# An audio tower on one core: the third layer's bias rows set up by GpSimd and ScalarE, and the order of all engines drawn up anew

## The chip, the cores and the metric

The kernel runs on one core of a Trainium2 chip. The metric is the device time of one execution in microseconds. The program is written engine by engine: TensorE (PE: matmul, with PEld for its weight loads), VectorE (DVE), ScalarE (ACT), GpSimd (POOL) and SyncE (SP, which only issues transfers here) each have an instruction list of their own, run it in order, and wait for each other by semaphores.

## The reference

A convolution with normalization, an attention and a mixture of six experts over 32 sequences of 750 tokens with 64 channels, cut to what matters:

```python
y = depthwise_conv(x, w, stride 2, 5 taps) + b            # (32, 375, 64)
h = prelu((y - mean(y)) * rsqrt(var(y) + 1e-3) * gamma + beta)   # mean, var of a sequence
n = layernorm(h)
q, k, v = split(n @ W_qkv + b_qkv);  q -= mean(q);  k -= mean(k)
k2 = l2_normalize(k*k / (sum(k*k) + 1e-7), over tokens)
q2 = l2_normalize(q*q / (sum(q*q) + 1e-7), over channels)
h = h + (v + q2 @ (k2^T v) / sqrt(N)) @ W_out + b_out
f = layernorm(h)
p = softmax(relu(f @ router_w1 + b) @ router_w2 + b);  top_w, top_i = top_k(p, 2)
g = softmax(top_w)                                        # gates of the two best experts
out = h + sum over the two best e of
      g_e * (relu(relu(f @ w1[e] + b1[e]) @ w2[e] + b2[e]) @ w3[e] + b3[e])
```

## The kernel before

The 32 sequences are worked on in 16 pairs, with the two sequences' 64 channels stacked on 128 partitions; the 375 tokens are three tiles of 125. The work on a pair is cut into six stages, and step `s` works on stage 0 of pair `s`, stage 1 of pair `s - 1`, up to stage 5 (the store) of pair `s - 5`. So there are 21 steps: six written out at the start (`begun` marks what is done once, in step 0), ten in a loop of two, five written out at the end. In a step each engine has one fixed list of instructions that mixes the stages; this list is what the change draws up anew. Buffers are double (`slot`).

Stage 0 is the convolution (ScalarE's tap L761, VectorE's taps L947 to L974), the statistics (L982, L989), the batch norm with a power on GpSimd (L453), and the first layer norm's sum (L1150) behind ScalarE's square (L846). Stage 1 is the layer norm and attention, stage 2 the second layer norm and router, stages 3 and 4 the experts. The gates of a pair go to DRAM and come back spread over the partitions (`spread_gates`, `gb`).

What is done once, in step 0: the weights `W_v` and `W_out` are multiplied (TensorE L574, L575; the copies of the result L995, L996), weights and biases are centred and split into a high and a low half-precision part (`stack_hi` on ScalarE L826, `stack_lo` on GpSimd L456). And the third layer's bias rows are laid: the third product adds `b3` and the second layer's biases through a matrix of 128 rows, one for each gate, in high and low parts. For it VectorE copies `b2` and the identity into place in 21 small instructions (L1111, L1113), reduces rows of the identity (L1101, L1102, L1115, L1119), TensorE multiplies (L710, L712), and VectorE spreads, rounds and adds (L1206 to L1211).

The loads of the weights are issued by SyncE, one behind the other, and count in one semaphore `s_w`; each that uses a weight waits for all of them:

```python
for dst, src in weight_loads:
    sp.dma_start(dst, src).then_inc(s_w, 16)
load(1, 1)                       # x of the second pair
...
pe.wait_ge(s_w, 16 * len(weight_loads))   # TensorE, ahead of L574
```

Names: `bx`, `bk`, `bt`, `bl`, `bs`, `bh` are PSUM banks; `bn` holds the batch norm's columns; `hl1`, `l1` are the first layer norm's halves before and behind the transpose; in rows of the trace the digits of names are left out (`b` is `b3`, `w` is `w2` or `w3`, `b_parts` is `b3_parts`).

Of the kernel before, what the change touches and what calls it, by code (L numbers as in the profile page):

```python
# [6 lines left out]
F16 = mybir.dt.float16  # L7
# [4 lines left out]
EPS_BATCH = 1e-3  # L12
# [26 lines left out]
def audio_tower(nc, x, w, const, out, E, H, RH, TAPS):  # L39
# [23 lines left out]
    with ExitStack() as ctx:  # L63
# [6 lines left out]
        def sem(name):  # L70
# [26 lines left out]
        b3_in = sb("b3_in", [E, C])  # L97
# [7 lines left out]
        b3_high = sb("b3_high", [128, NT, 2, C], F16)  # L105
        b3_parts = sb("b3_parts", [128, NT, 2, C], F16)
# [78 lines left out]
        B3 = Chain(sem("third_bias"), "rows parts chosen mixed spread high parted")  # L185
# [82 lines left out]
        RECIP_SUM = Done(sem("recip_sum"))  # L268
# [20 lines left out]
        GATE_PARTS_TURNED = Done(sem("gate_parts_turned"))  # L289
# [11 lines left out]
        EXPERT1_RELU_21 = Done(sem("expert1_relu_21"))  # L301
# [21 lines left out]
            (kv_row[:, 0:C], w["b_k"]), (rank_in[:, :], const["rank"]), (b3_in[:, :], w["b3"][0:E]),  # L323
            (wr2_in[:, :], w["wr2"]), (w2[:, :, :], w["w2"]),
            (w3[:, :, :], w["w3"]),
        ]
        FILLS = 23
# [35 lines left out]
        def _(sp):  # L363
# [12 lines left out]
            for dst, src in weight_loads:  # L376
                sp.dma_start(dst, src).then_inc(s_w, 16)
            load(1, 1)

            def step(s, slot, at_work):  # L380
# [7 lines left out]
                if on4:  # L388
                    sp.wait_ge(gates_out[slot], moved(p4, slot, 1))
                    for half in range(2):  # L390
                        of = half
                        sp.dma_start(gb[half * C:(half + 1) * C, slot, :, 1, :, :].rearrange("p j n t -> p j (n t)"),
                                     by_expert[slot, 1, of::2, :].unsqueeze(0).to_broadcast([C, J, T])
                                     ).then_inc(gates_in[slot][1], 16)

                    for half in range(2):
                        of = half
                        sp.dma_start(gb[half * C:(half + 1) * C, slot, :, 0, :, :].rearrange("p j n t -> p j (n t)"),
                                     by_expert[slot, 0, of::2, :].unsqueeze(0).to_broadcast([C, J, T])
                                     ).then_inc(gates_in[slot][0], 16)  # L400
                if begun:
                    sp.wait_ge(SET.sem, SET.at("low_bias", 0))
                    sp.dma_start(kv_bias[1:2, :, :], kv_lo[:, :, :]).then_inc(s_b, 16)
# [5 lines left out]
                if on3:  # L409
                    sp.wait_ge(GATES_COPIED.sem, GATES_COPIED.at(p3))  # L410
                    sp.dma_start(spread[1 - slot].rearrange("b e t -> (b e) t"), gateT[G:ROWS, 1 - slot, :]).then_inc(gates_out[1 - slot], 16)

# [6 lines left out]
        def _(pool):  # L419
            pool.wait_ge(s_fill, FILLS)  # L420

            def step(s, slot, at_work):
                begun, on0, on1, on2, on3, on4, on5 = at_work
                p0, p1, p2, p3, p4, p5 = s, s - 1, s - 2, s - 3, s - 4, s - 5
                if on2:
                    pool.wait_ge(Q_CLAMPED.sem, Q_CLAMPED.at(p2))
                    nc.gpsimd.tensor_tensor(at[:, 1, :], at[:, 0, :], minus_half[0:TP, :], ALU.pow).then_inc(Q_RLEN.sem, 1)  # L427
# [16 lines left out]
                if on2:  # L444
# [5 lines left out]
                                            ALU.subtract).then_inc(LOW2.sem, 1)  # L450
                if on0:
                    pool.wait_ge(BN_VAR_EPS.sem, BN_VAR_EPS.at(p0))
                    nc.gpsimd.tensor_tensor(bn[:, slot, 5:6], bn[:, slot, 4:5], minus_half[:, 0:1], ALU.pow).then_inc(BN_RSTD.sem, 1)  # L453
                if begun:
                    pool.wait_ge(SET.sem, SET.at("high", 0))
                    nc.gpsimd.tensor_tensor(stack_lo[:, :], stack[:, :], stack_hi[:, :], ALU.subtract  # L456
                                            ).then_inc(SET.sem, 1)
                if on1:
# [3 lines left out]

                    pool.wait_ge(H_PLUS_V.sem, H_PLUS_V.at(p1))
                    nc.gpsimd.tensor_tensor(hvb[:, 1 - slot, :, :], hv[:, 1 - slot, :, :], b_wide[:, :, :], ALU.add)  # L464

                    pool.wait_ge(K_CLAMPED.sem, K_CLAMPED.at(p1))
                    nc.gpsimd.tensor_tensor(kn[:, 1:2], kn[:, 0:1], minus_half[:, 0:1], ALU.pow).then_inc(K_RLEN.sem, 1)
# [4 lines left out]
        def _(pe):  # L472
            pe.wait_ge(s_c, 32)

            def step(s, slot, at_work):
# [33 lines left out]
                if on4:  # L509
# [5 lines left out]
                    if worked(p4):  # L515
                        pe.wait_ge(GATED_10.sem, GATED_10.at(p4))
                    nc.tensor.matmul(bh[0][:, 0:T], w2[:, 2, :], e1[:, slot, 2, 0 * NT:1 * NT, :],  # L517
                                     start=True, stop=True).then_inc(EXPERT2_PRODUCT_20.sem, 1)
                if on1:
# [13 lines left out]
                if on3:  # L533
                    if worked(p3 - 1):
# [4 lines left out]
                                     l2[:, 1 - slot, 0 * NT:1 * NT, :], start=False, stop=True).then_inc(EXPERT1_PRODUCT_00.sem, 1)  # L539
                if on1:  # L540
# [13 lines left out]
                    if opening(p1):  # L554
                        pe.wait_ge(B3.sem, B3.at("parted", 0))
# [15 lines left out]
                if begun:  # L571
                    pe.wait_ge(s_w, 16 * len(weight_loads))
                    pe.wait_ge(s_fill, FILLS)
                    nc.tensor.matmul(bh[0][:, 0:C], wvT, wout, start=True, stop=True)  # L574
                    nc.tensor.matmul(bh[1][0:1, 0:C], bv, wout, start=True, stop=True).then_inc(SET.sem, 1)  # L575
                if on4:
                    pe.wait_ge(GATED_21.sem, GATED_21.at(p4))
                    for j in range(J):
# [19 lines left out]
                if begun:  # L598
                    pe.wait_ge(SET.sem, SET.at("vwc", 0))
                    nc.tensor.matmul(bt[:, 0:1], centre, bq, start=True, stop=True).then_inc(SET.sem, 1)  # L600
# [7 lines left out]
                if on0:  # L608
                    pe.wait_ge(BN_VAR_C.sem, BN_VAR_C.at(p0))
                    nc.tensor.matmul(bs[:, BN0 + 1:BN0 + 2], average, bn[:, slot, 3:4], start=True, stop=True).then_inc(BN_VAR.sem, 1)  # L610
                if on3:
                    nc.tensor.matmul(bh[1][:, 0:T], stack_hi[:, E0 + 2 * 128:E0 + 3 * 128],
                                     l2[:, 1 - slot, 1 * NT:2 * NT, :], start=True, stop=False)
                    nc.tensor.matmul(bh[1][:, 0:T], stack_lo[:, E0 + 2 * 128:E0 + 3 * 128],
                                     l2[:, 1 - slot, 1 * NT:2 * NT, :], start=False, stop=True).then_inc(EXPERT1_PRODUCT_21.sem, 1)
# [22 lines left out]
                if on3:  # L638
                    pe.wait_ge(GATES_LOW.sem, GATES_LOW.at(p3))
                    nc.tensor.transpose(bl[:, 0:TP], gate_parts[:, 1 - slot, :], ident16[0:TP, 0:TP]).then_inc(GATE_PARTS_TURNED.sem, 1)  # L640
# [13 lines left out]
                if begun:  # L654
                    pe.wait_ge(SET.sem, SET.at("mean", 0))
                    nc.tensor.matmul(bh[0][:, 0:C + 1], ones[:, :], b_mix[:, :], start=True, stop=True).then_inc(BOUT.sem, 1)
# [7 lines left out]
                if on2:  # L664
                    if worked(p2 - 1):
                        pe.wait_ge(EXPERT1_RELU_21.sem, EXPERT1_RELU_21.at(p2 - 1))
# [41 lines left out]
                if begun:  # L708
                    pe.wait_ge(B3.sem, B3.at("parts", 0))
                    nc.tensor.matmul(bk[0][:, 0:C], b3_of[:, :], b3[:, :], start=True, stop=False)  # L710
                    for j in range(J):
# [567 lines left out]
```

## Time and profile before

| | |
|---|---|
| median of 3 runs | 349.24 us (348.65 to 350.32) |
| the profiled execution | 347.89 us, its span 346.1 us |
| TensorE busy | 302.2 us (87%) |
| VectorE busy | 278.2 us (80%) |
| ScalarE busy | 231.6 us (67%) |
| GpSimd busy | 173.9 us (50%) |
| DMA | 29.02 MB, 84 GB/s in the mean |

The span is the time from the first to the last event of the profiled execution. "Busy" is the time in which an engine works on an instruction; an engine can be busy for less than the span and still set it, in the stretches where the others wait for it.

### The profile page before, as it was taken

What the parts mean: (1) busy time and instruction counts of PE and PEld (TensorE: products, weight loads), DVE (VectorE), ACT (ScalarE), POOL (GpSimd) and SP (SyncE); (2) the same over time, 40 slices, a digit from 0 to 9 for tenths busy, and PEclk for the clock granted to TensorE, in tenths of its full rate; (3) what the DMA queues carried; (4) which work ended last, traced back from release to release, by engine and by line L of the source; (5) the groups of instructions that cost most, each with busy time, mean ns of one, the idle gap of its engine ahead of it and who ended that gap; (6) DMA issues with size and microseconds to landing.
All of it is one profiled execution on the core that took longest, in us unless ns stands there. A gap on an engine that the chain in (4) does not pass through costs nothing.

```text
span 346.1 us, 6652 instructions
## 1 busy us (share of the span) xinstructions
PE 302.2 (87%) x2096; PEld 206.1 (60%) x2096; DVE 278.2 (80%) x989; ACT 231.6 (67%) x536; POOL 173.9 (50%) x181
## 2 busy tenths in 40 slices
PE   1316667869999999999999999999999999998883
PEld 1215555747585858585858585858585857564341
DVE  6696638678989898989898989898989898765731
ACT  3234364579797979797979797979797978564320
POOL 0022364457575756565656565656565656553000
PEclk9999986689999999999999999999999999999999
DMA  4311000025352626272617261726162633425250
GB/s 109 81 39 34 17 2 0 2 66 116 73 131 64 143 68 137 48 157 61 141 42 160 58 144 44 158 51 151 44 158 46 156 87 71 100 59 131 70 116 22
DMA packets 43897, 29.02 MB, mean 84 GB/s; under 512 B 26888, under 2 KB 43880, under 8 KB 43880
## 3 DMA queue, kind: packets, MB, share of 16 engines
q1 hardware_dynamic: 43736, 28.80, 36.5%
q8 instruction: 8, 0.13, 0.2%
q14 instruction: 9, 0.07, 0.1%
q10 hardware_dynamic: 144, 0.01, 0.0%
HBM read 25.44 MB, written 3.36 MB: 83 GB/s over the span
## 4 chain that ended last, share of the span: by engine, by line
PE 75%; DVE 10%; ACT 5%; DMA 3%; issue 2%; POOL 2%; SPq 1%; DVEq 0%; ACTq 0%; POOLq 0%
PE bt L580 9%; PE bx L684 4%; PE bs L678 4%; PE bh L531 3%; PE bs L691 3%; PE bh L490 3%; PE bt L717 3%; PE bs L651 3%; PE bh L517 3%; PE bh L498 3%; PE bs L634 3%; PE bh L512 2%; PE bh L706 2%; DMA gb<-spread_gates 2%; PE bx L505 2%
## 5 line engine op out<-in xcount | busy, mean ns | idle before, releaser
L453 POOL TENSOR_TENSOR bn<-bn,minus_half 128x1 f32<-128x1 f32 x16 | 9.0, 561 | 55.0 <-DVE bn L1024 55.0
L580 PE MATMUL bt<-e2g,w 128*64 128x375 f32 x192 | 33.8, 486 | 1.2 <-DVE e2g L952 1.1
L449 POOL TENSOR_TENSOR hl<-t,hl 125x384 f16<-125x384 f32 x16 | 19.5, 1220 | 27.6 <-ACT hl L780 27.6
L427 POOL TENSOR_TENSOR at<-at,minus_half 125x6 f32<-125x6 f32 x16 | 21.3, 1333 | 19.5 <-DVE at L1124 19.5
L430 POOL TENSOR_TENSOR ln<-ln,minus_half 125x6 f32<-125x6 f32 x16 | 21.3, 1331 | 12.3 <-DVE ln L1156 12.3
L446 POOL TENSOR_TENSOR ln<-ln,minus_half 125x6 f32<-125x6 f32 x16 | 21.3, 1329 | 8.5 <-DVE ln L938 8.4
L580 PEld LDWEIGHTS bt<-e2g,w 128*64 128x64 f32 x192 | 12.3, 135 | 17.7 <-issue 15.1
L433 POOL TENSOR_TENSOR h<-hvb,att 125x384 f32<-125x384 f32 x16 | 18.7, 1166 | 7.9 <-DVE att L1189 7.9
L798 ACT ACTIVATE e_out<-bt 128x375 f32<-128x375 f32 x16 | 7.7, 484 | 21.9 <-PE bt L583 21.9
L822 ACT ACTIVATE yn<-y,bn 128x375 f32<-128x375 f32 x16 | 14.5, 903 | 11.6 <-DVE bn L1043 11.5
L742 ACT ACTIVATE xT<-bx 128x375 f32<-128x375 f32 x16 | 13.6, 851 | 10.4 <-PE bx L483 9.5
L684 PE MATMUL bx<-centre_f,h 128*125 128x130 f32 x96 | 16.8, 318 | 3.5 <-DVE h L1081 3.4
L460 POOL TENSOR_TENSOR hv<-hc,v 125x384 f32<-125x384 f32 x16 | 14.9, 932 | 5.5 <-ACT v L810 3.9
L678 PEld LDWEIGHTS bs<-batches,q 128*125 128x125 f32 x96 | 12.9, 205 | 6.4 <-issue 6.4
L464 POOL TENSOR_TENSOR hvb<-hv,b_wide 125x384 f32<-125x384 f32 x16 | 16.0, 1000 | 1.3
L1047 DVE TENSOR_TENSOR y_out<-bt,y_out 125x384 f32<-125x384 f32 x16 | 8.9, 558 | 9.4 <-PE bt L644 8.8
L684 PEld LDWEIGHTS bx<-centre_f,h 128*125 128x125 f32 x96 | 13.7, 213 | 3.9 <-DVE h L1081 3.9
L717 PEld LDWEIGHTS bt<-kvn,q 128*125 128x125 f32 x96 | 11.9, 187 | 6.9 <-ACT kvn L857 6.9
L436 POOL TENSOR_TENSOR hl<-t,hl 125x384 f16<-125x384 f32 x16 | 15.0, 935 | 1.6 <-ACT hl L747 1.6
L678 PE MATMUL bs<-batches,q 128*125 128x64 f32 x96 | 14.7, 294 | 1.2 <-DVE kn L1040 1.2
L947 DVE SCALAR_TENSOR_TENSOR y<-xT,cols,y 128x375 f32<-128x375 f32 x16 | 9.7, 604 | 6.9 <-ACT y L761 6.9
L717 PE MATMUL bt<-kvn,q 128*125 128x132 f32 x96 | 14.1, 284 | 1.1 <-ACT kvn L857 1.1
(256 smaller groups left out, 1095.5 us busy)
## 6 DMA issues: line engine op xcount, KB each, us to landing
gb<-spread_gates SPq DMA_DIRECT2D x64, 281.2 KB, 5.6
x_in<-x_dram SPq DMA_DIRECT2D x64, 93.8 KB
out_dram<-y_out SPq DMA_DIRECT2D x32, 93.8 KB
spread_gates<-gateT SPq DMA_DIRECT2D x16, 17.6 KB
const_in<-squares_const SPq DMA_DIRECT2D x1, 192.0 KB, 2.4
stack<-stack_dram SPq DMA_DIRECT2D x1, 192.0 KB
w<-w_dram SPq DMA_DIRECT2D x1, 192.0 KB
stack<-stack_dram SPq DMA_DIRECT2D x1, 96.0 KB
```

The costliest lines, as they stand in the source:

```text
L427: nc.gpsimd.tensor_tensor(at[:, 1, :], at[:, 0, :], minus_half[0:TP, :], ALU.pow).then_inc(Q_RLEN.sem, 1)
L430: nc.gpsimd.tensor_tensor(ln1[:, 1 - slot, 2, :], ln1[:, 1 - slot, 1, :], minus_half[0:TP, :], ALU.pow).then_inc(RSTD1.sem, 1)
L433: nc.gpsimd.tensor_tensor(h2[:, slot, :, :], hvb[:, slot, :, :], att[:, slot, :, 0:C], ALU.add).then_inc(H2.sem, 1)
L436: nc.gpsimd.tensor_tensor(hl1[:, 1 - slot, :, 1, :], t1[:, 1 - slot, :, :], hl1[:, 1 - slot, :, 0, :], ALU.subtract).then_inc(LOW1.sem, 1)
L446: nc.gpsimd.tensor_tensor(ln2[:, 2, :], ln2[:, 1, :], minus_half[0:TP, :], ALU.pow).then_inc(RSTD2.sem, 1)
L449: nc.gpsimd.tensor_tensor(hl2[:, slot, :, 1, :], t2[:, slot, :, :], hl2[:, slot, :, 0, :], ALU.subtract).then_inc(LOW2.sem, 1)
L460: nc.gpsimd.tensor_tensor(hv[:, 1 - slot, :, :].rearrange("p (j b) c -> p j b c", j=NT), centred(hc[:, 1 - slot, :]), v[:, 1 - slot, :, :, ...
L464: nc.gpsimd.tensor_tensor(hvb[:, 1 - slot, :, :], hv[:, 1 - slot, :, :], b_wide[:, :, :], ALU.add)
L580: nc.tensor.matmul(bt[b * C:(b + 1) * C, 0:T], w3[:, j, :], e2g[:, slot, j, b * NT:(b + 1) * NT, :], start=j == 0, stop=False, skip_group_ ...
L678: i = nc.tensor.matmul(bs[0:TP, AT0 + 2 * j:AT0 + 2 * j + WIDE], q4[:, 1 - slot, j, :], batches[:, :], start=True, stop=True, skip_group_c ...
L684: i = nc.tensor.matmul(bx[0:TP, j * 130:(j + 1) * 130], h[:, slot, j, :], centre_f[:, :], start=True, stop=True)
L717: i = nc.tensor.matmul(bt[0:TP, 2 * j * VW:2 * (j + 1) * VW], q2[:, 1 - slot, j, :], kvn[:, 1 - slot, :], start=True, stop=True, skip_grou ...
```

## The change

The once-only work on the bias rows leaves VectorE's list in step 0. The four reductions over the identity go ahead of step 0 on VectorE; the copies of `b2` and the identity go to GpSimd, nine instructions instead of 21 (`LAID`); the spreading (six activations), rounding and the product with -1 or 0 go to ScalarE (`b3_minus`), the last sum to GpSimd. `b3` is loaded into its place directly, without the tile `b3_in`, and for that its load must come behind the fill of this place: it is issued last, behind the second pair's x.

```diff
@@ SyncE @@
             load(0, 0)
-            for dst, src in weight_loads:
+            for dst, src in weight_loads[:-1]:
                 sp.dma_start(dst, src).then_inc(s_w, 16)
             load(1, 1)
+            sp.wait_ge(s_fill, FILLS - 2)
+            for dst, src in weight_loads[-1:]:
+                sp.dma_start(dst, src).then_inc(s_w, 16)
@@ GpSimd, step 0 @@
+                    for part in range(3):
+                        pool.tensor_copy(b3_of[0:E, part * ROWS + G:part * ROWS + ROWS]...,
+                                         ident[0:E, 0:E].unsqueeze(1).unsqueeze(3).to_broadcast([E, 2, E, NT]))
+                    for e in range(E):
+                        i = pool.tensor_copy(b2_of[half, e // 2, 0:3 * ROWS]..., b2[half, e // 2:e // 2 + 1]...)
+                    i.then_inc(LAID.sem, 1)
                     pool.wait_ge(BN_VAR_EPS.sem, BN_VAR_EPS.at(p0))
                     nc.gpsimd.tensor_tensor(bn[:, slot, 5:6], bn[:, slot, 4:5], minus_half[:, 0:1], ALU.pow).then_inc(BN_RSTD.sem, 1)
+                    pool.wait_ge(B3.sem, B3.at("minus", 0))
+                    nc.gpsimd.tensor_tensor(b3_parts[:, :, :, :], b3_mix[:, :, :, :], b3_minus[:, :, :, :], ALU.add).then_inc(B3.sem, 1)
@@ ScalarE, step 0 @@
+                    nc.scalar.activation(b2_neg[:, :], b2[:, :], ACT.Copy, scale=-1.0)
...
+                    for j in range(NT):
+                        for b in range(2):
+                            i = nc.scalar.activation(b3_mix[:, j, b, :], bk[0][:, 0:C], ACT.Copy,
+                                                     scale=own_row[:, 2 * j + b:2 * j + b + 1])
+                    nc.scalar.activation(b3_high[:, :, :, :], b3_mix[:, :, :, :], ACT.Copy).then_inc(B3.sem, 1)
+                    nc.scalar.activation(b3_minus[:, :, :, :], b3_high[:, :, :, :], ACT.Copy, scale=low_part[:, :]).then_inc(B3.sem, 1)
```

Beside this, all lists are ordered anew. In the loop GpSimd's, ScalarE's and VectorE's lists are mostly the same circle, cut at another place; three small instructions of VectorE (a gate's first columns, a mean, a reciprocal) and some of ScalarE's copies move by a few rows; TensorE does the second half of the third expert pair's first product ahead of the first half; SyncE issues the gates' transfers right behind their spread and ahead of the next x load.

SyncE, from its third to its last transfers of the set-up, before (each row is a transfer, from DRAM on the right to SBUF on the left):

```order
8 L377 DMA rank_in<-rank_const 128x8
9 L377 DMA b_in<-b_dram 6x64
10 L377 DMA wr_in<-wr_dram 33x6
11 L377 DMA w<-w_dram 128x384
12 L377 DMA w<-w_dram 128x192
13 L370 DMA x_in<-x_dram 125x3x64 x4
14 L403 DMA kv_bias<-kv_lo 1x15x26 [waits setup]
```

and after:

```order
8 L378 DMA rank_in<-rank_const 128x8
9 L378 DMA wr_in<-wr_dram 33x6
10 L378 DMA w<-w_dram 128x384
11 L378 DMA w<-w_dram 128x192
12 L371 DMA x_in<-x_dram 125x3x64 x4
13 L382 DMA b<-b_dram 6x64 [waits filled]
14 L415 DMA kv_bias<-kv_lo 1x15x26 [waits setup]
```

The load of `b3` moved from ahead of four weights to behind the four x transfers of the second pair.

VectorE, step 0, from the first tap of the convolution to the batch norm's first column, before (`setup` is the chain of once-only steps; its first is TensorE's product of `W_v` and `W_out`):

```order
34 L947 SCALAR_TENSOR_TENSOR y<-xT,cols,y 128x375 [waits tap0,filled]
35 L958 SCALAR_TENSOR_TENSOR y<-xT,cols,y 128x375 [waits tap1]
36 L966 SCALAR_TENSOR_TENSOR y<-xT,cols,y 128x375 [waits tap2]
37 L974 SCALAR_TENSOR_TENSOR y<-xT,cols,y 128x375 [waits tap3]
38 L982 BN_STATS stats<-y 128x6 [waits tap4]
39 L989 BN_AGGR bn<-stats 128x2 [waits bn_stats]
40 L995 COPY stack<-bh 128x64 [waits setup]
41 L996 COPY kv_row<-bh 1x64
42 L1003 TENSOR_TENSOR bn<-bn,bs 128x1 [waits bn_mean]
```

and after:

```order
37 L949 TENSOR_TENSOR own_row<-own_gate,row_of 128x6 [waits own_rows]
38 L1026 SCALAR_TENSOR_TENSOR y<-xT,cols,y 128x375 [waits tap0]
39 L1031 COPY stack<-bh 128x64 [waits setup]
40 L1032 COPY kv_row<-bh 1x64
41 L1041 SCALAR_TENSOR_TENSOR y<-xT,cols,y 128x375 [waits tap1]
42 L1049 SCALAR_TENSOR_TENSOR y<-xT,cols,y 128x375 [waits tap2]
43 L1054 SCALAR_TENSOR_TENSOR y<-xT,cols,y 128x375 [waits tap3]
44 L1062 BN_STATS stats<-y 128x6 [waits tap4]
45 L1069 BN_AGGR bn<-stats 128x2 [waits bn_stats]
46 L1079 TENSOR_SCALAR bqc<-bt 128x1 [waits setup]
```

The two copies that wait for TensorE's first weight product stood behind the statistics and now stand behind the first tap; the seven small instructions from `bqc` on now come ahead of the batch norm's deviation.

VectorE, the end of step 0, before:

```order
77 L1111 COPY b_of<-cols 64x2x3 x6
78 L1113 COPY b_of<-const_in 6x36
79 L1115 TENSOR_REDUCE own_gate<-row_of 128x6
80 L1119 TENSOR_TENSOR own_row<-own_gate,row_of 128x6 [waits third_bias]
81 L1150 TENSOR_REDUCE ln<-sq 125x6 [waits squared1]
```

and after:

```order
72 L1160 SCALAR_TENSOR_TENSOR h<-yn,cols 128x375 [waits normed]
73 L1185 COPY b_mean<-bh 125x1 [waits b_out_spread]
74 L1186 COPY b_wide<-bh 125x384
75 L1207 TENSOR_REDUCE ln<-sq 125x6 [waits squared1]
76 L1216 TENSOR_SCALAR ln<-ln 125x6 [waits sum1]
```

The bias rows' instructions that stood between the activation `h` and the layer norm's sum are gone, and two copies of the output bias stand there.

## Rows read from the trace of the kernel before

**Rows 1.** The page: span, busy us and share by engine, gates' transfers.

```profile
span 346.1 us, 6652 instructions
...
PE 302.2 (87%) x2096; PEld 206.1 (60%) x2096; DVE 278.2 (80%) x989; ACT 231.6 (67%) x536; POOL 173.9 (50%) x181
...
gb<-spread_gates SPq DMA_DIRECT2D x64, 281.2 KB, 5.6
```

**Rows 2.** The chain that ended last, whole span: start us, us, what.

```profile
62.42 1.47 PE bs L678 x6
...
81.34 0.80 PE bs L678 x6
...
161.28 2.04 PE bt L580 x12
...
178.62 2.04 PE bt L580 x12
```

**Rows 3.** Busy us by engine over 18 us of the loop, the sum's row.

```profile
sum 18.00, PE 17.98 PEld 12.22 DVE 16.64 ACT 14.81 POOL 10.89; mean PE 0.50 PEld 0.34 DVE 0.46 ACT 0.41 POOL 0.30
```

**Rows 4.** The chain in the first 50 us: start us, us, what.

```profile
10.50 0.62 DVE y L947
...
11.14 0.62 DVE y L958
...
13.76 0.20 DVE bn L989
...
16.05 0.08 DVE bn L1024
...
20.17 0.10 DVE low_part L1101
...
27.98 0.64 PE bx L483 x3
...
32.10 0.72 ACT l L772
```

**Rows 5.** Timeline, first 60 us: start us, us, engine, line, operation, idle before it.

```profile
7.89 0.89 PE L505 MATMUL bx<-const_in,x_in 125*128 125x125 f32 x3 [1.48 <-DMA x_in<-x_dram]
...
9.04 0.83 SPq L377 DMA_DIRECT2D w<-w_dram  x2
...
9.91 3.76 SPq L370 DMA_DIRECT2D x_in<-x_dram  x4
...
11.71 0.69 PE L574 MATMUL bh<-head 64*128 64x64 f32 x2 [2.94 <-DMA w<-w_dram]
...
12.33 0.37 PE L575 MATMUL bh<-head 64*1 64x64 f32 x2
...
13.86 0.19 DVE L995 COPY stack<-bh 128x64 f32<-128x64 f32 x1
...
16.87 0.16 DVE L1033 TENSOR_TENSOR bn<-bn,turned 128x1 f32<-128x1 f32 x1 [0.49 <-POOL bn L453]
...
21.93 0.49 ACT L846 ACTIVATE sq<-bx 125x384 f32<-125x384 f32 x1 [1.29 <-PE bx L684]
...
26.07 0.55 DVE L1150 TENSOR_REDUCE ln<-sq 125x6 f32<-125x384 f32 x1
```

**Rows 6.** Half microseconds behind the x load; last two columns: DMA share, GB/s.

```profile
15.50:16.00 0.50, 0.17 (x1) 0.09 (x1) 0.50 (x5) 0.00 (x0) 0.00 (x0) 1.00 0.40 90
16.00:16.50 0.50, 0.40 (x2) 0.40 (x2) 0.34 (x4) 0.00 (x0) 0.23 (x1) 1.00 0.19 42
```

**Rows 7.** Timeline, second step: GpSimd's addition and VectorE's multiplication.

```profile
39.43 0.93 POOL L460 TENSOR_TENSOR hv<-hc,v 125x384 f32<-125x384 f32 x1
39.49 0.88 DVE L1033 TENSOR_TENSOR bn<-bn,turned 128x1 f32<-128x1 f32 x1 [0.67 <-POOL bn L453]
```

**Rows 8.** Timeline in the loop: SyncE's gates issue, TensorE's x transposes.

```profile
214.40 1.63 SPq L392 DMA_DIRECT2D gb<-spread_gates  x2
...
223.90 0.49 PE L483 MATMUL bx<-const_in,x_in 125*128 125x125 f32 x3
```

More of the change, by code:

```diff
@@ L184, in audio_tower @@
         SET = Chain(sem("setup"), "vw vwc bq bqc mean scaled centred bias low_bias high low")
-        B3 = Chain(sem("third_bias"), "rows parts chosen mixed spread high parted")
+        B3 = Chain(sem("third_bias"), "mixed spread high minus parted")
+        OWN = Chain(sem("own_rows"), "rows chosen owned")
+        LAID = Done(sem("third_bias_laid"))
         WR2 = Done(sem("wr2_laid"))
@@ L387, in step @@
                         load(p0, slot)
[L388 to L403, printed above, removed]
                 if on5:
@@ L518, in step @@
                                      start=True, stop=True).then_inc(EXPERT2_PRODUCT_20.sem, 1)
+                if begun:
+                    pe.wait_ge(s_w, 16 * len(weight_loads))
+                    pe.wait_ge(s_fill, FILLS)
+                    nc.tensor.matmul(bh[0][:, 0:C], wvT, wout, start=True, stop=True)
+                    nc.tensor.matmul(bh[1][0:1, 0:C], bv, wout, start=True, stop=True).then_inc(SET.sem, 1)
                 if on1:
@@ L539, in step @@
                                      l2[:, 1 - slot, 0 * NT:1 * NT, :], start=False, stop=True).then_inc(EXPERT1_PRODUCT_00.sem, 1)
+                if begun:
+                    pe.wait_ge(s_w, 16 * len(weight_loads))
+                    pe.wait_ge(LAID.sem, LAID.at(0))
+                    nc.tensor.matmul(bk[0][:, 0:C], b3_of[:, :], b3[:, :], start=True, stop=False)
+                    for j in range(J):
+                        i = nc.tensor.matmul(bk[0][:, 0:C], b2_of[:, j, :], w3[:, j, :], start=False, stop=j == J - 1)
+                    i.then_inc(B3.sem, 1)
+                    pe.wait_ge(SET.sem, SET.at("vwc", 0))
+                    nc.tensor.matmul(bt[:, 0:1], centre, bq, start=True, stop=True).then_inc(SET.sem, 1)
                 if on1:
@@ L607, in step @@
                                      l2[:, 1 - slot, 0 * NT:1 * NT, :], start=False, stop=True).then_inc(EXPERT1_PRODUCT_20.sem, 1)
[L608 to L615, printed above, removed]
+                if begun:
+                    pe.wait_ge(SET.sem, SET.at("mean", 0))
+                    nc.tensor.matmul(bh[0][:, 0:C + 1], ones[:, :], b_mix[:, :], start=True, stop=True).then_inc(BOUT.sem, 1)
                 if on2:
@@ L707, in step @@
                                      start=True, stop=True).then_inc(EXPERT2_PRODUCT_00.sem, 1)
[L708 to L711, printed above, removed]
-                        i = nc.tensor.matmul(bk[0][:, 0:C], b2_of[:, j, :], w3[:, j, :], start=False, stop=j == J - 1)
-                    i.then_inc(B3.sem, 1)
                 if on1:
```

347 lines of the change are left out of this document (172 added, 175 removed).

## The prediction

> **What bounds the kernel now.** I read the page first, then the chain of work that ended last, then the first 60 us instruction by instruction. The page gives a span of 346.1 us with TensorE busy for 302.2 [rows 1]; the profiled run took 347.89 us, so 1.8 us lie around the span, and the median of the runs is 349.24. The chain repeats itself every 17.34 us in the loop (the third layer's product at 161.28 and 178.62) [rows 2], and a stretch of 18 us out of it has TensorE busy for 17.98, VectorE for 16.64 and ScalarE for 14.81 [rows 3]. The loop is TensorE's: an edit there pays only if it takes TensorE's own work away, and this change takes none. What can move the end is the filling of the pipeline, up to about 80 us, where one thread of waits runs through all engines, and its emptying.
>
> In the first step the chain is all VectorE from 10.50 us on [rows 4]: four taps of the convolution, the statistics (13.76), seven small instructions for the centring (up to 16.05), the centring of the weights, and at 20.17 the set-up of the bias rows. VectorE gets to the first layer norm's sum at 26.07, although ScalarE had squared its input by 22.42 (21.93 + 0.49) [rows 5]. So 3.6 us of the set-up lie on the path. It then goes over the bias rows' product and the second pair's transposes (27.98) to ScalarE, which copies that pair's turned layer norm at 32.10 [rows 4].
>
> **The change part by part.**
>
> 1. Taken off: of VectorE's work between 20.17 and 26.07 the small reductions go ahead of the loop, where VectorE stands idle until 10.50, and the copies go to GpSimd. The sum no longer waits for them: 26.07 - 22.45 = **-3.6 us**.
>
> 2. Added, the largest term: the order of the transfers. The load of `b3` was seventh of ten weights; it is now issued behind the second pair's four x transfers, and everybody who waits for the weights waits for all ten. Before, the last weight's issue ended at 9.04 + 0.83 = 9.87 and TensorE began its first weight product at 11.71, 1.84 us later [rows 5]. Now the x transfers are issued first: 9.91 to 13.67 before, 0.38 earlier with one transfer less ahead, so `b3` is issued from about 13.3 to 13.7. With the same 1.84 us it lands at 15.5. But the x data itself was still moving at 90 GB/s up to 16.0 and ended in the half microsecond behind that [rows 6], 15.9 when shifted by 0.38. I take 16.1, a little behind the x data, between 15.5 and 16.9 (the upper end: the first pair's second x half was used at 7.89, some 3.2 us after its issue, and 13.7 + 3.2 = 16.9) [rows 5].
>
> The Trainium skill, DMA: Bandwidth & Descriptors, "Queues, rings and completion order", says that a transfer's semaphore increment lands only after every earlier write of the DMA engine that carries it. By it `b3`, however small, is not seen before the x data of its engines is in: 15.9 or later rather than 15.5. No row of this trace shows a small transfer behind a large one.
>
> Who waits: TensorE's products of the head, and behind them on VectorE the two copies (13.86 before) that the new order puts between the first tap and the second. The products take 12.33 + 0.37 - 11.71 = 0.99 [rows 5], the copies 0.3 (0.19 each, overlapping). The second tap starts at 16.1 + 0.05 + 0.99 + 0.31 = 17.45 and not at 11.14 [rows 4]: **+6.3 us**. All of VectorE's work up to the layer norm is queued behind. Nothing covers this: VectorE has no other work ahead of the copies.
>
> 3. The seven small instructions that end at 16.05 [rows 4], 1.0 us of them, now stand ahead of the batch norm's deviation. TensorE's mean product (0.6) covers part of them: **+0.1 us**.
>
> 4. GpSimd's two jobs. The nine copies start at about 5.4 us, behind VectorE's fills, and are needed when the head products are done, at 17.1: they may take 1.3 us each before anyone waits, and GpSimd's 128x384 addition, with twenty times their elements, takes 0.93 [rows 7]. Free. The last sum of the rows (128x384) is queued right behind the power that the batch norm waits for, and its inputs, made by ScalarE in some 5 us (eight activations) behind the product at 17.1 to 19.1, are there at about 22, a microsecond before the power is done. So it runs just when VectorE multiplies by the power's result. That instruction takes 0.16 alone, and 0.88 in the next step, when GpSimd's 0.93 us addition (128x384 too) started beside it [rows 5, 7]. I take **+0.9 us**, between 0 (not met) and 1.6 (this instruction and its successor both held).
>
> The Trainium skill, GPSIMD Engine Reference, "Specifications", says that GpSimd's way to SBUF is shared with VectorE, with contention for VectorE instructions that have two SBUF inputs. The held instruction is such a one (`bn`, `turned`), and the trace agrees: 0.88 against 0.16 us. Without the rule the term would be 0, and the sum 2.0.
>
> 5. Behind the sum the path gets shorter: before, TensorE had the bias product ahead of the second pair's transposes, and ScalarE's copies of these kept it until 32.10. 26.07 to 32.10 is 6.0 us. The shortest thread through the same instructions (sum 0.55, variance 0.17, power 1.33, scaling 0.56, two halves 0.52 and 0.93 to 1.25, transposes 0.8, with 0.05 between them) is 5.2, at the least: **-0.8 us**, bounds 0 and -0.8.
>
> 6. In the loop: GpSimd's, ScalarE's and VectorE's instructions are cut at another place of the step, the two halves of one expert product change places, and a few small instructions move by one or two rows. TensorE's list has the same instructions. Cost 0, and ±0.6 us over the 16 pairs. The tail has the same thread: 0.
>
> Sum: -3.6 + 6.3 + 0.1 + 0.9 - 0.8 = **+2.9 us**. The profiled execution would go from 347.89 to 350.8, the median from 349.24 to **352.1 us**. Break-even is a landing at 13.2 us, before the transfer is even issued.
>
> **The rivals.**
>
> A. The gain arrives, because the weights' wait isn't felt: `b3` would be there with the others at 11.7. The copies still stand between the taps: second tap at 11.71 + 0.99 + 0.34 = 13.05, +1.9. Sum -3.6 + 1.9 + 0.1 + 0.9 - 0.8 = -1.5: **347.7 us**, not slower. For it: nobody needs `b3` itself before the bias product, and the product would have time. Against it: the program waits for the count of ten, and the issue stands behind four x transfers of 0.9 us. It decides below 13.2 us. With a landing at 15.5 and no hold on GpSimd's account it is 350.6, which is hardly slower.
>
> B. TensorE's clock. The same six products take 1.47 us in the third step (62.42) and 0.80 at 81.34 [rows 2]: the fill runs partly at 1.2 GHz, and only when it is dense at 2.4. The fill is moved against itself here. If two such stretches more ran at the high level, three groups of 0.67 each would be saved in each, about 4 us (an estimate): **348.1 us**. Against it: the steps behind the first keep their gaps.
>
> C. The gates' transfers, now issued straight behind the gates' spread, stand ahead of the x load. Before, the four x transfers (3.3 us) stood between the spread and the gates, issued from 214.40 [rows 8]. Now the gates go from about 211.5 and x from 214.5 to 217.8, its data behind that of the gates (5.6 us from issue to landing [rows 1]), near 221 for the first half and 223 for the second; TensorE wants them at 223.90 [rows 8] and 1.8 us later. If it is 1 us too late in ten steps, **362 us**. The slack is some 2 us, so I don't expect it.
>
> D. The new order finds 0.2 us per step in the loop that I see no wait for: -2.4 us over twelve steps, **349.7 us**, no change. Against it: 17.98 of 18 us busy.
>
> **How the numbers follow.** About 0.5% (1.7 us) is what a measurement of this kernel tells from no change: 347.5 to 351.0 is the same. Forecast 0.62, its own range 350.0 to 353.8 (landing 15.5 to 16.9 is -0.6 to +0.8, the hold -0.9 to +0.7, the path -0 to +0.8, the loop ±0.6), of which 0.06 lie below 351.0. A 0.12 (0.03 faster), B 0.10 (0.04 faster), C 0.07, D 0.09 (0.05 faster). Faster 0.12, same 0.25, slower 0.63. The range over all: 348.4 to 353.8.
>
> **What would show it.** Right: TensorE's first weight product near 16.1 us; VectorE idle from 11.1 to about 17.1 with that product as the reason; the layer norm's first sum at 29.8 (26.07 before); the copy at 32.10 near 35.0; the loop's period still 17.34; one of VectorE's small `bn` instructions in the first step near 0.9 us. Wrong: a first weight product before 13.5; a loop period off by over 0.05; a wait for `x_in` or `gb` in the loop; TensorE at the high level between 50 and 75 us.

## The result, and the profile after

| | before | after |
|---|---|---|
| median, same chip | 348.94 us (347.57 to 353.61, 6 runs) | 356.83 us (354.41 to 357.06, 6 runs) |
| ratio, 95% interval | | 1.0206 (1.0182 to 1.0230) |
| the profiled execution | 347.89 us, span 346.1 | 357.06 us, span 355.2 |

The changed kernel is 2.1% slower by the ratio, which leaves out the one slow run of the kernel before (353.61 us), and 7.9 us slower by the medians. Forecast were 2.9 us and a range up to 353.8: the direction was right, the size was not. Of the missing 5 us, 3.3 lie in the loop, where the prediction put nothing, and the rest in the filling.

The page of the changed kernel: TensorE is busy 7 us longer than before [rows 1], with as many instructions. VectorE has 26 instructions less, ScalarE and GpSimd 19 more.

```profile
span 355.2 us, 6666 instructions
...
PE 309.4 (87%) x2096; PEld 210.8 (59%) x2096; DVE 275.0 (77%) x963; ACT 233.8 (66%) x545; POOL 176.2 (50%) x191
```

**The first step** went nearly as forecast. Timeline (start us, us, engine, line, operation, idle before it and who ended it):

```profile
12.87 0.94 SPq L382 DMA_DIRECT2D b<-b_dram  x1
...
16.03 0.69 PE L541 MATMUL bh<-head 64*128 64x64 f32 x2 [7.65 <-DMA b<-b_dram]
...
17.05 0.23 DVE L1031 COPY stack<-bh 128x64 f32<-128x64 f32 x1 [6.42 <-PE bh L542]
...
17.32 0.59 DVE L1041 SCALAR_TENSOR_TENSOR y<-xT,cols,y 128x375 f32<-128x375 f32 x1
...
22.84 0.86 DVE L1112 TENSOR_TENSOR bn<-bn,turned 128x1 f32<-128x1 f32 x1 [0.68 <-POOL bn L475]
...
29.12 0.55 DVE L1207 TENSOR_REDUCE ln<-sq 125x6 f32<-125x384 f32 x1 [1.75 <-ACT sq L755]
...
34.34 0.80 ACT L805 ACTIVATE l<-bl 128x750 f16<-128x750 f16 x1 [0.36 <-PE bl L548]
```

TensorE waits for `b3` until 16.03 us (11.71 before [rows 5]), VectorE stands still for 6.42 us between its first and second tap, and the copy of the turned layer norm that ended the path at 32.10 us [rows 4] starts at 34.34, 2.2 us later.

**The loop** is what was not foreseen. The chain shows the third layer's product of successive steps:

```profile
97.37 2.04 PE bt L608 x12
114.78 2.04 PE bt L608 x12
132.38 2.04 PE bt L608 x12
149.80 2.04 PE bt L608 x12
167.85 2.04 PE bt L608 x12
185.28 2.04 PE bt L608 x12
...
308.84 2.04 PE bt L608 x12
```

Before, the distance was 17.34 us [rows 2]. Now it is 17.42 and 18.0 in turn: 167.85 - 149.80 = 18.05, 185.28 - 167.85 = 17.43. A difference of every second step is one of the two-step loop: its ten steps jump back four times, and there are four such long steps. (The 17.60 at 132.38 is the step that enters the loop.) What differs is seen in the timeline at the same place of two neighbouring steps. First the step in which the loop jumps back:

```profile
157.99 0.21 ACT L893 ACTIVATE rs<-rs 125x6 f32<-125x6 f32 x1 [0.31 <-DVE rs L1180]
158.41 0.49 ACT L755 ACTIVATE sq<-bx 125x384 f32<-125x384 f32 x1 [0.21 <-PE bx L707]
...
159.65 0.18 DVE L1219 RECIPROCAL rs<-rs 125x6 f32<-125x6 f32 x1
160.11 0.17 DVE L962 TENSOR_TENSOR gate<-mean,att 125x6 f32<-125x6 f32 x1 [0.28 <-issue]
...
161.35 0.56 DVE L985 TENSOR_TENSOR att<-bt,at 125x396 f32<-125x396 f32 x1
```

Then the step without the jump:

```profile
176.05 0.21 ACT L893 ACTIVATE rs<-rs 125x6 f32<-125x6 f32 x1 [0.31 <-DVE rs L1180]
176.25 0.49 ACT L755 ACTIVATE sq<-bx 125x384 f32<-125x384 f32 x1
...
177.56 0.18 DVE L1219 RECIPROCAL rs<-rs 125x6 f32<-125x6 f32 x1
177.66 0.13 DVE L962 TENSOR_TENSOR gate<-mean,att 125x6 f32<-125x6 f32 x1
...
178.78 0.56 DVE L985 TENSOR_TENSOR att<-bt,at 125x396 f32<-125x396 f32 x1
```

ScalarE needs 0.42 us from L893 to L755 instead of 0.20, VectorE 0.46 us from L1219 to L962 instead of 0.10. "issue" says that nobody is waited for; ScalarE's row names TensorE's L707, but that had ended 0.26 us earlier (157.24 + 0.91), and the chain calls this gap "issue" too. Both gaps stand at the end of the engine's loop body. The square, the sum and the attention's scaling `att` are one thread, and it runs on through GpSimd (`h`), ScalarE (a square) and VectorE (the second layer norm's sum and, queued behind it, an expert's gated product) to TensorE, which needs that product; the chain of the jumping step shows it:

```profile
161.99 1.19 POOL h L443
...
163.20 0.53 ACT sq L790
...
163.76 0.55 DVE ln L1008
164.31 0.53 DVE e2g L1011
...
164.88 0.90 PE bh L555 x2
```

Before, both lists were cut elsewhere: ScalarE's behind L863 (0.57 us), VectorE's behind L1200 (0.61 us), and steps with and without the jump look alike there. From L863 to ScalarE's next start it is 0.47 or 0.48 us in every step of the loop, from L1200 to VectorE's 0.74 or 0.75. The new cuts stand behind instructions of 0.21 and 0.18 us. Whether it is the longer instruction that covers the jump, or on VectorE a wait, no run separates. The Trainium skill, "Runtime: NRT & Kernel Launch", section "Instruction fetch mechanics", says that a taken branch whose target lies outside the fetched window has to wait for a fetch. The Trainium skill, "Advanced Engine Details and Errata", "Control Flow Timing", puts a compare-and-branch itself at about 108 ns. The gaps here are 0.22 and 0.36 us more than without the jump; which part of them is the fetch no run here shows.

### The profile page after: what moved, and what is told of

It reads as the page before. It is cut to its first block, busy times and chain, and to the rows that moved or that the text cites. A ratio compares the mean times of both kernels' runs of the same rounds, so it can differ in the third digit from the quotient of the medians.

```text
span 355.2 us, 6666 instructions
## 1 busy us (share of the span) xinstructions
PE 309.4 (87%) x2096; PEld 210.8 (59%) x2096; DVE 275.0 (77%) x963; ACT 233.8 (66%) x545; POOL 176.2 (50%) x191
## 4 chain that ended last, share of the span: by engine, by line
PE 65%; DVE 16%; ACT 6%; issue 4%; POOL 4%; SPq 3%; DMA 1%; DVEq 0%; ACTq 0%; POOLq 0%
PE bt L608 9%; PE bh L555 4%; PE bx L707 3%; PE bs L662 3%; PE bs L679 3%; PE bs L701 2%; POOL h L443 2%; PE bt L734 2%; PE bs L714 2%; PE bh L509 2%; PE bh L536 2%; PE bh L517 2%; SPq L371 2%; PE bl L622 2%; PE bk L652 2%
## 5 line engine op out<-in xcount | busy, mean ns | idle before, releaser
L707 PE MATMUL bx<-centre_f,h 128*125 128x130 f32 x96 | 16.8, 318 | 4.4 <-DVE h L1160 4.3
L707 PEld LDWEIGHTS bx<-centre_f,h 128*125 128x125 f32 x96 | 13.7, 213 | 4.8 <-DVE h L1160 4.8
L734 PE MATMUL bt<-kvn,q 128*125 128x132 f32 x96 | 15.1, 296 | 1.0 <-ACT kvn L768 1.0
L714 PE MATMUL bs<-v,k 125*128 125x132 f32 x96 | 14.9, 295 | 0.3 <-DVE at L1177 0.3
```

Source lines behind the costliest of these rows:

```text
L707: i = nc.tensor.matmul(bx[0:TP, j * 130:(j + 1) * 130], h[:, slot, j, :], centre_f[:, :], start=True, stop=True)
L714: i = nc.tensor.matmul(bs[:, 0:2 * VW], k2[:, 1 - slot, 2 * j:2 * j + 2, :].rearrange("p b c -> p (b c)"), v[:, 1 - slot, j, :, :].rearran ...
L734: i = nc.tensor.matmul(bt[0:TP, 2 * j * VW:2 * (j + 1) * VW], q2[:, 1 - slot, j, :], kvn[:, 1 - slot, :], start=True, stop=True, skip_grou ...
```

## The experiments

Three theories were tested. **1:** the place where the loop is cut costs 0.6 us in every second step. **2:** the small instructions that moved cost it. **3:** what is left is TensorE's clock in the filling. Beside them stood the terms of the prediction itself. Each kernel's ratio is to the kernel before on the same chip. Differences to the changed kernel are differences of medians from different chips; by the ratios they come out the same within 0.3 us. Where a kernel was executed once only, its period and its rows are used, not its time.

### The cut of the loop

`e1` moves ScalarE's and VectorE's cut in the changed kernel back and keeps the order of instructions:

```diff
 # ScalarE and VectorE: the block at the head of a step ...
-                if on1:
-                    act.wait_ge(CENTRED1.sem, CENTRED1.at(p1))      # ... to EXPERT1_RELU_11
-                if on3:
-                    V.tensor_tensor(gate[:, 1 - slot, 0:G]...       # ... to GATED_01
 # ... stands at the end of the step before
+                if on0:
+                    act.wait_ge(CENTRED1.sem, CENTRED1.at(p0))
+                if on2:
+                    V.tensor_tensor(gate[:, slot, 0:G]...
```

> The changed kernel with every instruction in the changed order; only the place where the two-step loop is cut goes back on ScalarE and VectorE: ScalarE's five groups from the square of the layer norm to the second expert's relu, and VectorE's from the sum of the gates to the second gated product, stand at the end of a step again and not at its start. Theory 1 (the jump back at the loop's end now falls into a thread without slack, 0.6 us in every second step): the third product's period, which alternates 17.42 and 18.0 us, is 17.42 throughout, the loop takes 2.6 to 3 us less, 353.9 us in all. Theory 2 (the moved small instructions delay the thread, wherever the cut is): 18.0 us stay, 356.8 us. Theory 3 (the rest is TensorE's clock in the filling): no change in the loop.

Measured: 353.56 us (12 runs), ratio to before 1.0106 (1.0075 to 1.0138); 3.3 us less than the changed kernel. Its twelve periods from the first third product take 209.22 us, 2.2 less than the changed kernel's 211.47; the rest of the 3.3 lies outside them. The chain:

```profile
147.97 2.04 PE bt L608 x12
165.44 2.04 PE bt L608 x12
```

The long steps are gone. GpSimd's list, which the change cuts elsewhere too, was left as it is, so that cut costs nothing that shows here. `e2` does the reverse to the kernel before: the end of ScalarE's step (square to relu) and of VectorE's (mean to second gated product) goes to the head of the next, with no instruction changing its rank.

> The mirror of the first: the kernel before, its order kept, with the cut of the loop on ScalarE and VectorE moved to where the changed kernel has it. Theory 1: the period of 17.34 becomes 17.34 and about 17.95 in turn, +2.6 to +3 us: 351.8 us. Theories 2 and 3: 349.0 us, no difference.

Measured: 351.85 us (12 runs), ratio 1.0042 (1.0011 to 1.0074), 1.6 us in the medians, less than the 2.6 to 3 expected. The long steps appear in a kernel that has nothing else of the change:

```profile
146.59 2.04 PE bt L580 x12
164.50 2.04 PE bt L580 x12
181.83 2.04 PE bt L580 x12
```

17.91 and 17.33. Over the twelve periods it is 304.73 - 94.42 = 210.31 us, 2.1 more than the 208.17 of before. Theory 1 holds in both directions, with 2.1 to 2.2 us in the loop rather than 2.6 to 3: four jumps at some 0.55 us each. `e8` moves ScalarE's cut back alone, `e10` VectorE's alone, as the two halves of the diff above.

> The changed kernel with the loop's cut back on ScalarE alone, VectorE's left. If the 0.6 us of every second step come from both cuts one behind the other in the same thread (0.21 on ScalarE, 0.28 and its sequels on VectorE), the slow steps take about 17.8 us; if VectorE's alone makes them, 18.0; if ScalarE's alone, 17.42.

> The changed kernel with the loop's cut back on VectorE alone, ScalarE's left: the complement of the eighth, which left slow steps of 17.88 us beside 17.42. If the two cuts' costs add, the slow steps take 17.5 to 17.6 us; if ScalarE's cut matters only together with VectorE's, 17.42.

Measured, one execution each (359.70 and 358.04 us, both longer than the changed kernel's, for they reach the first third product some 3 us later; see the levels below). The chain of the kernel with ScalarE's cut back, then of that with VectorE's:

```profile
152.96 2.04 PE bt L608 x12
170.86 2.04 PE bt L608 x12
```

```profile
152.44 2.04 PE bt L608 x12
170.03 2.04 PE bt L608 x12
```

17.90 and 17.59 in the long steps (later ones 17.85 to 17.88 and 17.56 to 17.57), over a floor of 17.44. VectorE's cut costs 0.44, ScalarE's 0.13, both 0.58: they add.

### The late load

`e3` leaves the changed kernel as it is but for one transfer:

```diff
-            load(1, 1)
             sp.wait_ge(s_fill, FILLS - 2)
             for dst, src in weight_loads[-1:]:
                 sp.dma_start(dst, src).then_inc(s_w, 16)
+            load(1, 1)
```

> The changed kernel with one transfer moved: the load of b3 (last of the weights) is issued ahead of the second pair's four x transfers, not behind them. If the late load costs what the prediction's largest term says, less the copies that stay between the taps (6.3 - 1.9 = 4.4 us): TensorE's first weight product near 12.0 instead of 16.0, the second tap near 13.3, 352.4 us. If TensorE's clock in the next steps of the filling decides how much of that arrives, the result lies between -1 and -7 us and the six products near 66 us show it. If the late load is hidden: 356.8 us.

Measured: 351.91 us (12 runs), ratio 1.0066 (1.0032 to 1.0100), 4.9 us less than the changed kernel.

```profile
11.51 0.69 PE L541 MATMUL bh<-head 64*128 64x64 f32 x2 [2.79 <-DMA b<-b_dram]
...
24.60 0.55 DVE L1207 TENSOR_REDUCE ln<-sq 125x6 f32<-125x384 f32 x1 [1.75 <-ACT sq L755]
```

The product comes 4.5 us sooner and so does the sum (24.60 against 29.12). `e11` keeps the late load and takes the two copies from between the taps:

```diff
                     ... .then_inc(TAP1.sem, 1)
-                if begun:
-                    dve.wait_ge(SET.sem, SET.at("vw", 0))
-                    V.tensor_copy(stack[:, V0:V0 + C], bh[0][:, 0:C])
-                    V.tensor_copy(kv_row[:, C:2 * C], bh[1][0:1, 0:C]).then_inc(SET.sem, 1)
 ...
                     ... .then_inc(K_RECIP.sem, 1)     # behind the batch norm's aggregate
+                if begun:
+                    ... the same three lines
 # likewise the group behind "bq", and TensorE's product for it, as the kernel before has them
```

> The changed kernel with b3 late as it is, but the two copies of the weight product not between the first and the second tap: behind the batch norm's aggregate, where the kernel before has them. By the prediction's second term the late load hurts through these copies, which stop four taps: they would still be at 17.05, but the taps and the statistics (3.2 us) would be done by then, and the first layer norm's sum comes 3 us earlier, near 26 and not 29.1. If the late product is itself what everything waits for, 29.1 stays.

Measured, one execution, 353.31 us: the sum at 28.50, only 0.6 us sooner. My expectation missed. (Most of what this execution gained on the changed kernel's came later in the filling, in the scatter that is shown below.)

```profile
17.45 1.49 PE L569 MATMUL bk<-w,b_of 128*128 128x64 f32 x6
18.73 0.53 PE L613 MATMUL bs<-bn,const_in 128*128 128x1 f32 x2
...
19.30 0.16 DVE L1079 TENSOR_TENSOR bn<-bn,bs 128x1 f32<-128x1 f32 x1 [1.88 <-PE bs L613]
```

With the taps done, the batch norm waits for its own mean product (L613), and this is queued on TensorE behind the head's and the bias product. Between 19.49 and 21.39 VectorE then still has the set-up's small instructions ahead of the batch norm's next one. The late weight stops two engines on this path: VectorE through the copies, TensorE through its queue, and taking one stop away leaves the other.

### The moved set-up alone

`e4` is the kernel before with its own order, and of the change only what its name says:

```diff
+            # VectorE, ahead of the loop: low_part, row_of, own_gate, own_row
+            # GpSimd, step 0: the nine copies into b3_of and b2_of
+            # ScalarE, ahead of the normalised y: b3_mix, b3_high, b3_minus
+            # TensorE, behind the head's products: the bias product
+            # GpSimd, behind stack_lo: b3_parts
-            ... VectorE's set-up in step 0 and its three instructions for b3_mix to b3_parts
+            ... b3 as the last weight, ahead of load(1, 1)
```

> The kernel before in its own order and with its own loop, with the moved set-up alone: the small reductions ahead of the loop on VectorE, the nine copies on GpSimd, the rows made by ScalarE and summed by GpSimd behind its 390-column subtraction, b3 loaded straight into its place as the last weight but ahead of the second pair's x; the bias product directly behind the head's products. By the prediction's terms 1 and 5, with no late load: the first layer norm's sum at 22.5 instead of 26.07, -3.6 us and up to -0.8: 344.6 to 345.5 us. If the set-up itself is not what counts and TensorE's clock or another thread takes its place: 348 to 350 us.

Measured: 346.27 us (6 runs), ratio 0.9876 (0.9835 to 0.9918), 4.0 us less than the 350.23 of the kernel before on this chip.

```profile
22.54 0.55 DVE L1172 TENSOR_REDUCE ln<-sq 125x6 f32<-125x384 f32 x1 [2.28 <-ACT sq L880]
```

3.5 us sooner than the 26.07 of before [rows 5], and the loop's period stays 17.35: the moved set-up is a gain of 1.2%; all of the loss lies in what `e4` leaves out, the late load and the new order.

### What else the loop lost

`e5` joins `e1` and `e3`.

> The changed kernel with both edits of the first and the third experiment: the loop's cut on ScalarE and VectorE back, and b3 issued ahead of the second pair's x. If the two causes are separate, their measured gains add (356.8 - 353.6 = 3.3 and 356.8 - 351.9 = 4.9): 348.6 us, level with the kernel before. If one hides the other: 351 us or more. The period would be 17.44 throughout, 0.09 above the kernel before, which stays to be explained.

Measured: 349.17 us (12 runs), ratio 0.9980 (0.9956 to 1.0003): of 8.2 us expected as a sum 7.7 came, and the period is 17.44. On top of it `e6` puts two small instructions of VectorE back, `e7` one of ScalarE (with a semaphore of its own):

```diff
 # e6, VectorE
-                    V.tensor_tensor(gate[:, slot, 0:G]..., mean..., att..., ALU.add)    # ahead of PART
+                    V.tensor_tensor(gate[:, slot, 0:G]..., mean..., att..., ALU.add)    # behind FIRST1
-                    V.scalar_tensor_tensor(out=mean...)      # behind GATED_00
+                    V.scalar_tensor_tensor(out=mean...)      # ahead of PART
 # e7, ScalarE
-                    nc.scalar.activation(parts_turned...)    # between SQUARED1 and EXP_GAP
+                    nc.scalar.activation(parts_turned...)    # between NORMED and EXP
```

> The fifth experiment's kernel, and on VectorE two small instructions (125x6) put back where the kernel before has them: the sum into the gates' first columns right behind the first maximum, and the mean ahead of the gates' product. Theory: they stand in the thread from the layer norm's sum to the attention's scaling, which is what the rest of the period hangs on: 17.44 becomes 17.35. Rival (ScalarE's copy of the turned gate parts ahead of the exponential is it): 17.44 stays.

> The fifth experiment's kernel with ScalarE's copy of the turned gate parts alone put back where the kernel before has it, behind the normalised y, so that it no longer stands between the layer norm's square and the exponential that the scaled keys wait behind. Theory of the rival: 17.44 becomes 17.35. By the theory that VectorE's two small instructions are it: 17.44 stays.

Measured, one execution each. The chain of `e6`, then of `e7`:

```profile
159.31 2.04 PE bt L608 x12
176.62 2.04 PE bt L608 x12
```

```profile
161.00 2.04 PE bt L609 x12
178.46 2.04 PE bt L609 x12
```

17.31 (345.92 us in that run), below the 17.35 expected, and 17.46 (348.68 us). VectorE's small instructions stood in the thread, so theory 2 is right as well, for 0.13 us a step; ScalarE's, which looked as guilty, changes nothing. VectorE's two were not moved one by one, but the mean stays between the reciprocal and `att` in `e6`, and only the gates' sum (L962, 0.13 us) has left that stretch.

### TensorE's levels in the filling

`e12` is the kernel before once more.

> The kernel before once more, unchanged, for a second look at its filling. Theory 3: the same instructions run through the filling at another mix of TensorE's two levels from one execution to the next: the third layer's first product does not start at 91.87 us again but anywhere from 91 to 95 us, with the first step (the layer norm's first sum at 26.07) and the loop's 17.35 unchanged. If it starts within 0.2 us of 91.87, the filling is repeatable, and the changed kernel's 3 us beyond the first step come from its order.

Measured, one execution: 350.49 us.

```profile
46.78 1.68 PE L717 MATMUL bt<-kvn,q 128*125 128x132 f32 x6 [0.72 <-ACT kvn L857]
```

```profile
25.90 0.55 DVE L1150 TENSOR_REDUCE ln<-sq 125x6 f32<-125x384 f32 x1
```

The first step is the same (25.90 against 26.07), the third product starts at 94.30 in the chain and not at 91.87. Of the differences that can be seen, the first: the attention's six products of the second step take 1.68 us here and, in the changed kernel, too:

```profile
49.26 1.68 PE L734 MATMUL bt<-kvn,q 128*125 128x132 f32 x6 [0.73 <-ACT kvn L768]
```

In the first profile of before they took 0.94 us. By these durations TensorE stood at the lower of its levels (1.2 and 2.4 GHz) in one execution and at the higher in the other, at the same instructions of the same kernel; the granted clock reads 1.00 in both stretches (46 to 48 us), so it is the durations that tell. A second difference follows from the shift: VectorE's small multiplication (L1033) of the fourth step takes 0.16 us at 78.85 in the first execution, and 0.89 at 80.34 in the second, held as in term 4 of the prediction. So the scatter is more than the levels alone. Theory 3 is right as a source of scatter; a cost of the change it was not shown to be. Four kernels with the changed order and the late load (after, `e1`, `e8`, `e10`) reach that product at 97.37, 95.66, 100.51 and 100.13 us, and their lists up to there are the same.

### A version that beats both

`e9` is `e6` with the copies behind the aggregate, as in `e11`, and GpSimd's sum of the rows behind `stack_lo`.

> The version that should beat both: the sixth experiment's kernel (changed order, cut of the loop back, b3 early, VectorE's two small instructions back), and in the first step the copies of the weight product behind the batch norm's aggregate as the kernel before has them, and GpSimd's last sum of the rows behind its 390-column subtraction. By the terms found: loop 17.31 us a step, the first layer norm's sum near 22.5 and not 24.6: 2 us less than the sixth (345.9 in one run, the fifth less 1.6 by the loop: 347.6 in the median): 344 to 346 us. If the sum's 2 us are lost again to TensorE's clock in the filling: 347 to 348 us.

Measured: 346.50 us (12 runs), ratio 0.9913 (0.9887 to 0.9940), just above the 344 to 346 expected. The period is 17.31, the first sum at 22.95, and with GpSimd's sum gone from beside it the batch norm's small multiplication is short again:

```profile
17.36 0.16 DVE L1072 TENSOR_TENSOR bn<-bn,turned 128x1 f32<-128x1 f32 x1 [0.68 <-POOL bn L475]
```

GpSimd's sum (23.05) now runs beside another small instruction of VectorE (L1179), which takes 0.46 us there, 0.17 in the changed kernel (L1216), so not all of the hold is saved. The kernel is 0.9% faster than before; beside `e4`'s 1.2% the intervals overlap, so the new order is not shown to add anything to the moved set-up.

## Why the prediction was wrong

**Term 1 (-3.6)** right: with the set-up off VectorE and `b3` early the sum comes at 22.54, -3.5.

**Term 2 (+6.3)** right in size: first weight product 16.03 against 16.1 forecast, second tap 17.32 against 17.45, +6.2. There is luck in it: SyncE issued `b3` from 12.87 to 13.81, not from 13.3 to 13.7, and the x data had ended by 15.5 us, not at 15.9 (from then to 17 the DMA share is 0.00). By the rule of the Trainium skill, DMA: Bandwidth & Descriptors, "Queues, rings and completion order", that the prediction named, `b3` is not seen before the x data is in. It was seen at 16.03, and the trace agrees; but the end of the issue and the 1.84 us of before give 15.65, also behind 15.5, so this trace does not test the rule. (`b3` stood ahead of three weights before, not of four.) The term's mechanism was half the story: I had only VectorE's copies waiting, but TensorE's queue stops the batch norm as well (`e11`).

**Term 3 (+0.1)** is too small to be told from the rest: the first sum came 3.05 us later (29.12), and terms 1, 2 and 4 as measured add up to 3.4.

**Term 4 (+0.9)** right, 0.7: 0.86 us beside GpSimd's sum, 0.16 without (`e9`). The Trainium skill, GPSIMD Engine Reference, "Specifications", says that GpSimd's way to SBUF is shared with VectorE where an instruction of VectorE has two SBUF inputs. The trace agrees.

**Term 5 (-0.8)** right: 29.12 to 34.34 is 5.2 us, 6.0 before.

So the filling is +2.2 us at the end of the first step's path (+2.9 forecast). Compared with the second execution of before, which ran at nearly the same levels as the changed kernel's (`e12`), it is 97.37 - 94.30 = +3.1 at the third product.

**Step 6 failed**: "Cost 0, and ±0.6 us over the 16 pairs. The tail has the same thread: 0." The twelve periods from the first third product to 308.84 take 211.47 us, 208.17 before: **+3.3 us**. With the cut back they take 209.27 (`e5`), so the cut costs 2.2; with VectorE's two small instructions back 207.58 (`e6`), so they cost 1.7; what is left of the new order gains 0.6 against before, which is what rival D spoke of, at a quarter of its size. The tail, from 308.84 to the span's end, takes 46.4 us against 46.1. The prediction's own sign of this error, a loop period off by over 0.05 us, came. Without the 3.3 us the median would be near 353.5 (an estimate, 356.83 - 3.3).

I read "17.98 of 18 us busy" [rows 3] as TensorE's work and hence as slack on all other engines. Three windows show that the one does not follow from the other, each one step of the loop with the same matmuls, of the changed kernel (the long step, then the short one) and of `e6` (span, TensorE's busy us behind it):

```profile
149.80:167.85 18.05, 17.83 (x132) 12.12 (x134) 16.20 (x57) 14.09 (x34) 10.80 (x11) 1.00 0.40 95
167.85:185.28 17.43, 17.40 (x133) 12.04 (x134) 16.02 (x57) 14.12 (x34) 10.80 (x11) 1.00 0.44 101
```

```profile
142.01:159.31 17.30, 17.27 (x133) 12.02 (x134) 15.99 (x57) 14.04 (x34) 10.79 (x11) 1.00 0.46 102
```

The same work is "busy" for 17.83, 17.40 or 17.27 us, all at the full granted clock: a good part of a wait is booked as busy time. The thread through `att`, `h`, the square and the sum ends at TensorE's L555 (L531 before). This pair of products in the chain, in `e6`, before, and in `e5`:

```profile
156.46 0.79 PE bh L555 x2
```

```profile
158.38 0.83 PE bh L531 x2
```

```profile
158.10 0.90 PE bh L555 x2
```

The chain names TensorE alone in all three steps. But of the 0.13 us by which `e5`'s step is longer than `e6`'s, 0.11 lie in this pair, which needs VectorE's gated product. In `e5` TensorE's weight load for it waits 0.2 us for that product in each of eleven steps, and in `e6` no such wait is seen: a wait that counts as busy. So the thread had next to no slack before: of what is added in it, almost all is added to the step (in `e2` 0.57 us in each long step).

Against `e12`, whose twelve periods take 208.13 us and whose tail 46.3, it is 3.1 + 3.3 + 0.1 = 6.5 us: the whole difference of the two spans (355.2 and 348.7). The medians differ by 7.9. Executions with the same mean granted clock differ by about 6: at 0.989 the changed kernel took 356.95 and 357.06 us, before took 350.62 to 351.25 (nine executions); at 0.961 it is 354.41 against 347.61 to 348.99 (five). Of 63 executions of before in the experiments, 30 had a clock of 0.951 to 0.961, where it took 347.61 to 350.63 us; of the changed kernel's six, one. So the rest of the 7.9 is in how the executions are spread over the levels. Whether the change itself shifts that spread, six executions don't show, and it stays open.

A sum of the prediction is off too: its own bounds for landing, hold, path and loop add up to +2.9 us, so its upper end would be 355.0 and not 353.8. The 356.8 lie above both.

**The rivals.** A (nobody waits for `b3`) is refuted by the 16.03. B (the clock gives back) did not come: the six products of the third step still take 1.49 us (62.92). And which level the filling meets differs from one execution to the next (`e12`), so rows of one execution don't foretell it. C (gates ahead of x) did not come: no wait for `x_in` or `gb` in the loop. D is told above.

## What to carry to other kernels

Where a loop's body is cut is a decision of its own for each engine: look for the gap marked "issue" at the jump, and move the cut out of the thread without slack; behind an instruction of some 0.6 us nothing of the jump was seen here, behind one of 0.2 us it was. A busy share of 100% does not prove that the other engines have slack; follow who ended the last wait ahead of the period's long instruction, and count every instruction moved into that thread, however small, times the number of steps. One profile of the filling does not tell a difference of 2 us: compare executions at like levels. And a small load that shares a semaphore with the weights belongs with the weights: behind 3.7 us of other issues it held TensorE's first weight product, and VectorE behind it, back by 4.5 us.

## What the runs showed of the hardware

The jump back of the two-step loop left a gap of 0.18 to 0.22 us on ScalarE behind an instruction of 0.21 us, and of 0.31 to 0.36 us on VectorE behind one of 0.18; behind instructions of 0.57 and 0.61 us steps with and without it were alike within 0.01 us. The same two products on TensorE counted as 0.79, 0.83 or 0.90 us busy, by how late VectorE's product came that they need. An issue of the 1.5 KB load took SyncE 0.94 us behind four x transfers and 0.33 us ahead of them. TensorE's level in the filling differs between executions of one kernel (six products in 0.94 or 1.68 us), and moves the start of the steady loop by 2.4 us (91.87 and 94.30 us), together with a small VectorE instruction that was held in one execution (0.89 us) and not in the other (0.16); over four kernels with the same list up to there the start differs by 4.9 us.
